# Two stages of a transformer stack with their per-engine orders of work rearranged

**Profile.** How to read it: one execution, slowest core, us unless ns; L and a number is a source line. 1 busy time by engine, 2 the same in 40 slices (tenths; PEclk the granted TensorE clock), 3 DMA queues, 4 the chain that set the end, 5 groups by cost and what they waited for, 6 DMA issues and landing times. The chain is left out here.

```text
span 5335.2 us, 92076 instructions
## 1 busy us (share of the span) xinstructions
PE 4608.6 (86%) x32476; PEld 3589.8 (67%) x32476; DVE 3361.5 (63%) x9943; ACT 1966.4 (37%) x4118; POOL 1811.2 (34%) x2246
## 2 busy tenths in 40 slices
PE   7888565656989699979998799999999977999978
PEld 5666344434868588866776688888888844778845
DVE  6999677777845333217886477777777753444344
ACT  3444233344434332215554233333333323222234
POOL 2222123333325423225552133333333222555522
PEclk9999878888989899989999899999999988999989
DMA  4666401111632322222221211101011036222233
GB/s 113 146 149 139 113 29 39 40 36 44 181 91 60 51 74 86 66 58 66 73 76 36 74 31 31 35 29 29 29 31 31 25 107 222 82 85 94 74 94 107
DMA packets 329714, 397.17 MB, mean 74 GB/s; under 512 B 66021, under 2 KB 289994, under 8 KB 318506
## 3 DMA queue, kind: packets, MB, share of 16 engines
q1 hardware_dynamic: 315946, 366.04, 24.2%
q0 software_dynamic: 13312, 25.25, 2.0%
HBM read 297.64 MB, written 93.55 MB: 73 GB/s over the span
## 5 line engine op out<-in xcount | busy, mean ns | idle before, releaser
L2528 PE MATMUL fa_h<-fa_xnT,fa_w 128*128 128x256 f32 x2048 | 484.9, 382 | 0.0
L2540 PE MATMUL fa_y<-fa_w,fa_hT 128*128 128x256 f32 x2048 | 462.5, 379 | 0.0
L2540 PEld LDWEIGHTS fa_y<-fa_w,fa_hT 128*128 128x128 f32 x2048 | 386.8, 190 | 65.0 <-issue 14.8
L2528 PEld LDWEIGHTS fa_h<-fa_xnT,fa_w 128*128 128x128 f32 x2048 | 382.2, 190 | 71.1 <-issue 13.2
L1013 PE MATMUL f_c_ps<-f_hs,f_diag 64*64 64x256 f32 x3072 | 229.7, 456 | 219.8 <-DVE f_hs L863 219.8
L2407 ACT ACTIVATE fa_hT<-fa_h,fa_b 128x256 f32<-128x256 f32 x512 | 214.6, 470 | 543.9 <-PE fa_h L2528 481.9
L1013 PEld LDWEIGHTS f_c_ps<-f_hs,f_diag 64*64 64x64 f32 x3072 | 133.1, 164 | 299.9 <-DVE f_hs L863 226.8
L423 DVE TENSOR_REDUCE a_mx<-a_score 128x16 f32<-128x1920 f32 x128 | 275.8, 2155 | 55.0 <-PE a_score L607 55.0
L2914 ACT ACTIVATE m_hT<-m_h,m_b 128x256 f32<-128x256 f32 x256 | 107.3, 470 | 404.0 <-PE m_h L2951 404.0
L1554 PE MATMUL r_h<-r_xnT,r_rw 128*128 128x256 f32 x1024 | 247.1, 390 | 0.7 <-ACT r_xnT L1504 0.7
L940 ACT ACTIVATE f_y<-f_c_ps,f_cbias 128x256 f32<-128x256 f32 x256 | 100.2, 474 | 373.5 <-PE f_c_ps L1013 373.4
(11 more groups left out here) (451 smaller groups left out, 11262.9 us busy)
## 6 DMA issues: line engine op xcount, KB each, us to landing
a_floor<-a_lowest SPq DMA_DIRECT2D x64, 960.0 KB, 8.3
cv_toep<-kernels SPq DMA_DIRECT2D x16, 2048.0 KB, 9.5
x<-a_xo SPq DMA_DIRECT2D x96, 256.0 KB, 4.1
f_xb<-x SPq DMA_DIRECT2D x64, 256.0 KB, 3.0
f_xres<-x SPq DMA_DIRECT2D x64, 256.0 KB, 3.0
a_xb<-x SPq DMA_DIRECT2D x64, 256.0 KB, 3.1
e_w<-in_L_ffn_ew SPq DMA_DIRECT2D x16, 1024.0 KB, 7.4
a_cb<-in_ctx SPq DMA_DIRECT2D x96, 90.0 KB, 1.9
```

The source lines that it names most:

```text
L2528: last = pe.matmul(h_ps[j % 2][:, c, :], w1[:, e, k, f:f + P], xnT[it.p][:, k, :], start=k == 0, stop=k == KD - 1)
L2540: last = pe.matmul(bank[:, t * D:(t + 1) * D], hT[e % 2][:, k, t * P:(t + 1) * P], w2[:, e, k, :], start=k == 0, stop=k == KE - 1)
```

**Old kernel.**

- median of 3 runs: 5341.27 us (5337.01 to 5341.69)
- the profiled execution: 5337.01 us, its span 5335.2 us
- busy share of the span: PE, DVE, ACT, POOL: 86%, 63%, 37%, 34%
- 500 to 600 us (a0): busy PE, DVE, ACT, POOL; granted clock: 84.8, 87.5, 46.7, 19.7 us; 1.00
- 1000 to 1100 us (f0): the same: 59.5, 78.9, 38.7, 33.8 us; 0.80
- a0: starts of clips(0) of two items in a row: 287.83 and 305.88 us
- f0: starts of scale_hidden of two items in a row: 800.79 and 821.30 us
- landing of the 64 loads of a_floor, 960 KB each, median: 8.3 us

**Computes.**

```python
x = x + _L0_xattn_ref(_layernorm(x, axis=-1), ctx_768, ...)
x = x + _L0_ffn_ref(_layernorm(x, axis=-1), w1, conv_w, conv_b, w2)

def _L0_xattn_ref(query, key_value, Wq, bq, Wk, bk, Wv, bv, Wo, bo):   # 16 heads of 16, 120 keys
    ...
    attn = jnp.einsum('bhqd,bhkd->bhqk', q, k) * scale
    attn = jnp.clip(attn, -CLAMP, CLAMP)                                # CLAMP = 10000
    attn = jax.nn.softmax(attn, axis=-1)
    ...
    return x @ Wo + bo

def _L0_ffn_ref(x, w1, conv_w, conv_b, w2):
    ...
    h = bit_linear(x, w1)                 # x rounded to 8 bits by its row's largest, w to -1, 0, 1
    h = depthwise_conv1d(h.transpose(0, 2, 1), conv_w, conv_b)
    h = h.transpose(0, 2, 1)
    h = jax.nn.silu(h)
    return bit_linear(h, w2)
```

**Patch.** In both stages the steps of VectorE, ScalarE and TensorE are listed in another order, in f0 those of GpSimd too. Some steps change their lag by one: put_max and low_out from 3 to 4 and to the head of their lists in a0, scale_hidden from 5 to 6 and to the head of its list in f0. In f0 hinv has two buffers and not four. The instructions are the same ones.

```diff
@@ heads_attention, clip @@
                 pipeline(dve, B, DEPTH, [
-                    (3, maxima(0)), (5, reciprocals), (4, clips(0)), (1, norm_stats), (3, maxima(1)), (1, norm), (5, weigh),
-                    (4, clips(1)), (3, put_max), (5, y_out)], **RUN)
+                    (4, put_max), (3, maxima(0)), (5, reciprocals), (4, clips(0)), (1, norm_stats), (3, maxima(1)), (5, weigh),
+                    (1, norm), (4, clips(1)), (5, y_out)], **RUN)
...
                 pipeline(act, B, DEPTH, [
-                    (2, xT_out), (5, raw_out), (2, q_out), (2, k_out), (4, exps(0)), (2, v_out), (3, low_out), (4, exps(1))], **RUN)
+                    (4, low_out), (2, xT_out), (5, raw_out), (4, exps(0)), (2, q_out), (2, k_out), (2, v_out), (4, exps(1))], **RUN)
...
                 pipeline(pe, B, DEPTH, [
                     (2, turn_x), (3, scores(0)), (5, attend(0)), (5, attend(1)), (4, shifted_scores(0)), (2, project_q), (2, project_k),
-                    (3, scores(1)), (5, widen), (2, project_v), (3, turn_max), (4, shifted_scores(1)), (5, project_o)], **RUN)
+                    (3, scores(1)), (5, widen), (2, project_v), (4, shifted_scores(1)), (3, turn_max), (5, project_o)], **RUN)
@@ ternary_feed_forward @@
-    hinv = [st.sb(f"hinv{p}", [P, TL]) for p in range(4)]
+    # hinv: two buffers, like hscale; hidden_scale and y_out use hinv[it.p]
...
             pipeline(pool, B, DEPTH, [
-                (5, spread(dg2, hscale, hq, HQ, dg2_ready, row2_done)), (5, scale_hidden), (1, roots_of),
+                (6, scale_hidden), (5, spread(dg2, hscale, hq, HQ, dg2_ready, row2_done)), (1, roots_of),
                 (2, spread(dg, ainv, quant, QN, dg_ready, row_done))], unroll=4, history=4)
...
             pipeline(dve, B, DEPTH, [
-                (4, h_out(0)), (4, h_out(1)), (5, hidden_max(1)), (6, round_hidden), (1, norm_stats), (5, hidden_scale), (4, h_out(2)),
-                (2, quantise), (4, h_out(3)), (7, y_out), (4, hidden_max(0))], unroll=4, history=4)
+                (4, h_out(0)), (4, h_out(1)), (6, round_hidden), (5, hidden_max(1)), (7, y_out), (4, h_out(2)), (5, hidden_scale), (1, norm_stats),
+                (4, h_out(3)), (2, quantise), (4, hidden_max(0))], unroll=4, history=4)
...
             pipeline(act, B, DEPTH, [
-                (4, silu(0)), (3, row_out(aux, row, row_done, row_ready, h_ready, 4)), (4, sizes(0)),
-                (5, row_out(aux2, row2, row2_done, row2_ready, multiplied, 1)), (3, turn_out), (6, quantised), (4, silu(1)), (4, sizes(1))], unroll=4, history=4)
+                (6, quantised), (4, silu(0)), (3, turn_out), (3, row_out(aux, row, row_done, row_ready, h_ready, 4)),
+                (5, row_out(aux2, row2, row2_done, row2_ready, multiplied, 1)), (4, sizes(0)), (4, silu(1)), (4, sizes(1))], unroll=4, history=4)
...
             pipeline(pe, B, DEPTH, [
-                (4, up(0)), (3, turn), (4, up(1)), (7, down), (4, conv(0)), (5, turn_max), (4, up(2)), (4, up(3)),
-                (3, make_row(aux, dg, dg_ready, row_done, row_ready)), (5, make_row(aux2, dg2, dg2_ready, row2_done, row2_ready)), (4, conv(1))], unroll=4, history=4)
+                (4, up(0)), (4, up(1)), (7, down), (4, conv(0)), (5, turn_max), (4, up(2)), (3, make_row(aux, dg, dg_ready, row_done, row_ready)),
+                (3, turn), (4, up(3)), (5, make_row(aux2, dg2, dg2_ready, row2_done, row2_ready)), (4, conv(1))], unroll=4, history=4)
```

More of the change, by code:

```diff
@@ L709, in ternary_feed_forward @@
     stt, mv, rs = ([st.sb(f"{n}{p}", [P, TL, k]) for p in two] for n, k in (("st", 6), ("mv", 2), ("rs", 1)))
-    amax, ascale, ainv, hmax, hscale = ([st.sb(f"{n}{p}", [P, TL]) for p in two]
-                                        for n in ("amax", "ascale", "ainv", "hmax", "hscale"))
-    hinv = [st.sb(f"hinv{p}", [P, TL]) for p in range(4)]
+    amax, ascale, ainv, hmax, hscale, hinv = ([st.sb(f"{n}{p}", [P, TL]) for p in two]
+                                              for n in ("amax", "ascale", "ainv", "hmax", "hscale", "hinv"))
     qx = [st.sb(f"qx{p}", [P, TL, D], BF16) for p in two]
@@ L891, in hidden_scale @@
                 c.add(dve.reciprocal(hscale[p][:], hmax[p][:]))
-                dve.tensor_scalar(hinv[it.at][:], hmax[p][:], back[:, 1:2], None, ALU.mult)
+                dve.tensor_scalar(hinv[p][:], hmax[p][:], back[:, 1:2], None, ALU.mult)
                 c.wait()
@@ L905, in y_out @@
                 for t in range(TL):
-                    last = dve.scalar_tensor_tensor(xo[it.p][:, t, :], y_ps[:, t, :], hinv[it.at][:, t:t + 1],
+                    last = dve.scalar_tensor_tensor(xo[it.p][:, t, :], y_ps[:, t, :], hinv[it.p][:, t:t + 1],
                                                     xres[it.p][:, t, :], ALU.mult, ALU.add)
```

**Forecast.** VectorE and TensorE nearly full, then a ring through DRAM, were to bound the attention, VectorE the feed-forward; +180 - 125 = +55, plus 10 for the clock, gave 5406 us, range 5335 to 5480.

**Outcome.** Change in run time: +1.3%.

| | before | after |
|---|---|---|
| median, beside each other | 5341.48 us | 5410.66 us |
| range | 5337.01 to 5346.33 | 5403.19 to 5420.22 |
| ratio, 95% interval | 1 | 1.0131 (1.0112 to 1.0149) |
| span of the profiled execution | 5335.2 us | 5419.7 us |
| a0: mean pass, clips(0) to clips(0), without the first and last ones | 18.05 us | 24.62 us (22.78 to 26.29) |

The kernel is 1.3% slower. The first stage lost 6.6 us a pass and the second won 4.2. In the middle of the stage a pass took 20.5 us before and takes 16.0 to 16.6 us after, 16.26 in the mean of 20 passes, so the gain is 4.2 us there too.

What follows compares the result with a forecast made beforehand.

Steps and rivals of the forecast that it cites:

- Opposite directions: Two stages, 32 passes each: the clipped attention loses 180 us, the ternary feed-forward gains 125 us, the sum being +55.
- The ring of the attention: Clipped attention: exps(1), low_out, floor store and load, both clips follow in a ring, 23.6 us a pass, 5.6 more.
- the trip through DRAM: Clipped attention, row floors: store until load is issued 1.8 us, landing 6.4 to 8.3, say 7.
- The clock: Clipped attention: idle TensorE may lose clock; 10 us added to the sum.
- The feed-forward's chain: Ternary feed-forward: scale_hidden, round_hidden and the steps through quantise make 16.6 us a pass, 3.9 less, -125 us over 32.
- 4.3 us of blocking: Feed-forward's quantise: a two-column operation stands 4.48 us beside GpSimd's scale_hidden; running scale_hidden after quantise removes about 4.3 us.
- VectorE sets the pace: Ternary feed-forward before the change: VectorE was taken to bound the pass of 20.5 us.

**Why the prediction was right in its sum, and where its steps missed.**

The main cause of the measured outcome: in the clipped attention ScalarE writes the row bounds (low_out) only after the second exponential of the item before, which itself waits for the second clip, where it used to write them ahead of both. Everything that the next clip needs starts behind low_out: the bounds' way through DRAM, and on VectorE and TensorE put_max, attend and the reciprocal. With low_out alone put back, the changed kernel fell from 5410.66 to 5291.25 us and the attention's pass from 24.62 to 20.61 us. With the first exponential, exps(0), put back behind q_out as well, it took 5227.45 us. The attention's part cost 201 us in all, about 180 of them in ScalarE's list; with the feed-forward's part alone the kernel took 5209.87 us, 130 less than before. 201 - 130 = 71, against the 69 us measured.

**Opposite directions, and their sum.** The prediction had +180 us for the attention, -125 for the feed-forward and 10 for a lower clock, 5406 us. Measured were +201, -130 and 5410.66 us. The direction was right, and both sizes to about a tenth.

**The ring of the attention.** It was forecast that the second exponential, low_out, the store and the load of the bounds and the two clips follow each other in a ring of 23.6 us a pass, which starts again where it ends. From the start of clips(1) to that of clips(0) it had 13.7 us. The pass shown in the trace has 13.65, the mean is 14.16. That is right. From clips(0) to clips(1) it had 9.5 us. In the middle of the stage the shortest is 9.21, the longest 11.1, the mean 10.45. This term was mis-sized by 1 us, and the trace shows where. From the timeline of the changed kernel, in a pass of 22.87 us the steps ahead of clips(1) read:

```profile
182.46 1.12 PE L593 MATMUL a_front<-a_wv,a_cb 96*120 96x256 f32 x4 [2.34 <-ACT a_qa L497]
183.52 1.14 PE L638 MATMUL a_score<-a_qa,a_kda 32*120 32x256 f32 x16
```

and in one of 25.09 us:

```profile
205.26 1.82 PE L593 MATMUL a_front<-a_wv,a_cb 96*120 96x256 f32 x4 [2.34 <-ACT a_qa L497]
207.01 2.08 PE L638 MATMUL a_score<-a_qa,a_kda 32*120 32x256 f32 x16
```

TensorE stands idle 2.34 us for q_out in both. In the second the same matmuls take 1.6 and 1.8 times as long, as at the lower of the two clock levels, 1.2 and not 2.4 GHz. Between the two clips of the first pass, which are 9.21 us apart, the granted clock was 1.00; between those of the second, 10.8 us apart, it was 0.84. The Trainium skill, "TensorE: Matmul & The Clock Gate", section "What's actually happening", has it that the half clock is the default and activity releases it; by the granted clock of 1.00 in the full stage before and 0.85 in the one with idle time, the trace agrees.

**What held the ring.** The prediction named the trip through DRAM as what the pass turns on. That step missed: the trip is only one of two paths behind low_out. After the change VectorE waited for the load ahead of clips(0) 23 times in 32; in the other passes put_max, attend and the reciprocal came last, and they take 8.84 us from the end of low_out (312.41 to 321.25 in the pass shown). The prediction had 1.8 + 7 = 8.8 us for the trip and did not add up the other path; that the two are equally long, and its ring therefore fits both, was luck. With the bounds of the item before loaded a pass early and no wait for them left, the changed kernel still took 5386.23 us, 24 less. With TensorE's idle time ahead of attend filled by matmuls it took 5404.31 us, 6 less: attend was quicker, and the clip waited for the load in every pass. No run took both away at once. With low_out put back, the way from its end to clips(0) is no shorter (9.4 us in a pass of its trace), but it starts about 3 us earlier, and that gave 119 us.

**The clock.** It was forecast as 10 us. The mean pass is 24.62 us and the ring of the prediction 23.6: about 1 us a pass, 32 us in all, most of it in the part between the clips where the slow matmuls are seen. How much of it is the clock alone was not shown.

**The feed-forward's chain.** It was forecast that 4.3 us of blocking go, that a wait for GpSimd's scale_hidden takes part of their place, and that a chain of 16.6 us a pass is left, from scale_hidden over VectorE's list to the next scale_hidden. The chain is there: the two scale_hidden of the trace start 939.22 and 955.84 us, 16.62 us apart; the passes in the middle take 16.0 to 16.6 us, 15.92 with the short ones at the end. The two-column operation of quantise fell from 4.48 to 0.17 us. What missed is that VectorE sets the pace before the change. It also waited for TensorE and ScalarE then, which the prediction did not name. The view of VectorE's waits in the stage shows it. Before (712 to 1320 us):

```profile
DVE f_hs L863 <- PE f_h_ps L998: 92.5, 28, 4.6
DVE f_pair L871 <- ACT f_yabs L948: 22.1, 28, 0.8
```

and after (912 to 1400 us):

```profile
DVE f_y L897 <- POOL f_y L796: 91.7, 29, 3.2
DVE f_hs L862 <- PE f_h_ps L997: 16.9, 33, 1.1
```

A pass before held a block of 4.3 us, 3.3 us of waiting for TensorE (92.5 / 28) and 0.8 for ScalarE (22.1 / 28). After, it holds 3.2 (91.7 / 29) for GpSimd and 0.5 (16.9 / 33) for TensorE. So the block went, and one wait took the place of another: 4.1 us of waiting before, 3.7 after. With GpSimd's scale_hidden alone put back, the block stood at 3.67 us again, but the pass was 17.86 us and not 20.1: the wait for scale_hidden was gone, and 2.3 us (58.7 / 26) of waiting for TensorE were left. Less than half of the gain (1.9 of 4.2 us) hangs on the place of scale_hidden.

The wait for TensorE before the change reads so in the timeline of the kernel before:

```profile
807.62 4.25 PE L1013 MATMUL f_c_ps<-f_hs,f_diag 64*64 64x256 f32 x48 [7.31 <-DVE f_hs L863]
...
812.55 1.29 DVE L863 TENSOR_TENSOR f_hs<-f_h_ps,f_row 128x512 f32<-128x512 f32 x2 [3.15 <-PE f_h_ps L998]
```

The last h_out of an item, h_out(3), stood behind quantise and so behind the block. TensorE idled 7.3 us ahead of the second half of the convolution, which then took 4.25 us, and the next item's first matmuls and h_out(0) waited behind it. After the change h_out(3) stands ahead of quantise, the convolution runs beside quantise, and both its halves take 2.82 us. That the place of h_out(3) is what did it is read from the trace; it was not put back alone.

The block itself is as the Trainium skill, "GPSIMD Engine Reference", section "1. Specifications", says: GpSimd shares its way to the on-chip memory with VectorE, and contends with operations of VectorE that run in a mode with two ports or have two inputs there. The trace agrees: the two-column scalar operation stood 4.48 us beside GpSimd's 4.50 us one, and an f_best maximum, whose two inputs are halves of one tile there, took 0.72 us beside GpSimd's diagonals where it takes 0.42 alone, while h_out, which reads one of its two inputs from the matmuls' memory, ran at its usual pace (1.28 us for two) beside scale_hidden.

**What to carry to other kernels.**

In a pipeline of in-order engines, price a step by what starts behind it and not by how busy its engine is: 0.7 us of work on an engine that was busy less than half of the time, moved behind a 1.9 us exponential that itself waits for the clip, cost 119 us here. When two paths of like length leave the same step, shortening either one gives little (24 and 6 us); move the step. When a change takes away a block, look for the wait that stands in its place before counting the block as gain.

**What the runs showed of the hardware beyond what was expected.**

The passes of the changed attention are not steady: 22.8 to 26.3 us with the same instructions, where those of the kernel before all lie at 18.0 to 18.2 in the middle of the stage. Two things vary. From clips(0) to clips(1) it is 9.2 us where the matmuls ahead of clips(1) run at full speed, and up to 11.1 where they take up to 1.8 times as long, as at the lower clock. From clips(1) to the next clips(0) it is 13.2 to 15.5 us, with a wait for the floor load of up to 3.1 us; the loads landed after 6.4 to 12.8 us. GpSimd's scale_hidden took 4.50 us beside VectorE's blocked operation and 4.72 us in the new order, in which VectorE works beside it.
